# Top-64 attention: four tiles' final counts move from ScalarE to VectorE, and unsure rows are settled two score copies later

**Profiler page.** How to read it: one execution, slowest core, us unless ns; L and a number is a source line. 1 busy time by engine, 2 the same in 40 slices (tenths; PEclk the granted TensorE clock), 3 DMA queues, 4 the chain that set the end, 5 groups by cost and what they waited for, 6 DMA issues and landing times. The chain is left out here.

```text
span 2933.0 us, 55251 instructions
## 1 busy us (share of the span) xinstructions
PE 1475.4 (50%) x9104; PEld 937.6 (32%) x9104; DVE 2348.1 (80%) x9125; ACT 2497.3 (85%) x8774; POOL 1048.7 (36%) x1493
## 2 busy tenths in 40 slices
PE   3354454555554555554555544554536445554543
PEld 2132333333333333333333322333323323333322
DVE  1688888888888788888878888887888888888873
ACT  1698997979998899998989989899889879998892
POOL 5332332333342334433334334333334234433113
PEclk8556666666666666666656666666566666666556
DMA  4333332333332334332233433232333224332111
GB/s 70 50 48 55 55 60 49 59 64 59 63 58 52 60 61 70 63 66 49 55 65 55 70 59 59 51 59 58 67 50 59 52 50 70 63 66 41 32 32 44
DMA packets 451923, 166.71 MB, mean 57 GB/s; under 512 B 245616, under 2 KB 451440, under 8 KB 451520
## 3 DMA queue, kind: packets, MB, share of 16 engines
q1 hardware_dynamic: 451136, 162.38, 31.6%
q0 software_dynamic: 384, 0.33, 0.1%
HBM read 102.57 MB, written 59.24 MB: 55 GB/s over the span
## 5 line engine op out<-in xcount | busy, mean ns | idle before, releaser
L981 ACT ACTIVATE act_junk<-score_sb,guess 128x256 int8<-128x256 f32 x3072 | 1532.7, 528 | 59.5 <-DVEq L1251 30.2
L981 ACT ACTIVATION_READ_ACCUMULATOR act_junk<-score_sb,guess 128x1 f32 x3072 | 678.2, 221 | 0.0
L1016 ACT ACTIVATE unfit<-score_sb,thr 128x256 bf16<-128x256 f32 x1024 | 434.4, 529 | 129.9 <-DVEq L1455 129.9
L769 PE MATMUL ps_s<-ks,qs 96*128 96x256 bf16 x1024 | 239.4, 360 | 544.3 <-DVE score_sb L1189 529.6
L783 PE MATMUL ps_e<-qs,ks 99*128 99x256 bf16 x1024 | 363.3, 364 | 255.7 <-ACT unfit L1016 188.6
L1189 DVE TENSOR_SCALAR_CACHE_REDUCE score_sb<-ps_s 128x256 f32<-128x256 f32 x1024 | 399.2, 413 | 41.7 <-PE ps_s L769 34.6
L804 PE MATMUL ps_o<-pT_sb,v_aug 128*32 128x256 f32 x2048 | 301.7, 523 | 172.6 <-ACT o_sb L1032 126.7
L787 PE MATMUL ps_e<-dropb,unfit 128*128 128x128 bf16 x2048 | 365.5, 278 | 0.0
L566 POOL CAST split<-proj 128x512 bf16<-128x512 f32 x64 | 39.3, 614 | 900.3 <-ACT proj L965 833.3
L1025 ACT ACTIVATE pT_sb<-ps_e 128x512 f32<-128x512 f32 x512 | 310.8, 608 | 52.9 <-PE ps_e L787 52.5
L1328 DVE TENSOR_SCALAR_CACHE_REDUCE masked<-score_sb,following 128x256 f32<-128x256 f32 x768 | 320.2, 473 | 38.4 <-DVE following L1313 14.9
(11 more groups left out here) (179 smaller groups left out, 3472.0 us busy)
## 6 DMA issues: line engine op xcount, KB each, us to landing
rows<-q_scr SPq DMA_DIRECT2D x192, 128.0 KB, 5.0
rows<-k_scr SPq DMA_DIRECT2D x192, 128.0 KB, 4.9
o_scr<-o_sb SPq DMA_DIRECT2D x128, 128.0 KB, 2.8
q_scr<-split SPq DMA_DIRECT2D x32, 384.0 KB, 2.7
k_scr<-split SPq DMA_DIRECT2D x32, 384.0 KB, 2.7
x_in<-in_x SPq DMA_DIRECT2D x32, 256.0 KB, 2.8
ctx_sb<-in_ctx SPq DMA_DIRECT2D x32, 256.0 KB, 3.0
v_scr<-proj SPq DMA_DIRECT2D x32, 256.0 KB, 5.9
```

What stands on the lines that cost most here:

```text
L769: ins = nc.tensor.matmul(ps_s[:, n % 2, jh * TOK:(jh + 1) * TOK], qs[u][0:SPLITS, h, 8 * jh:8 * jh + 8, :].rearrange("d j t -> d (j t)"), ...
L981: ins = nc.scalar.activation(act_junk[:, t % JUNK, :], score_sb[:, slot, t, :], ACT.Sign, scale=-1.0, bias=guess[slot % 2][:, r, 0, t:t + ...
L1016: ins = nc.scalar.activation(unfit[:, n % MASKS, jh, :], score_sb[:, slot, t, :], ACT.Relu, scale=-1.0, bias=thr[:, slot, t:t + 1])
```

**Old kernel.**

| what | value |
|---|---|
| median of 3 runs | 2934.9 us (2929.99 to 2935.6) |
| time of the profiled execution | 2934.91 us |
| its span | 2933.0 us |
| ScalarE (ACT) busy | 2497.3 us, 85% |
| VectorE (DVE) busy | 2348.1 us, 80% |
| TensorE (PE) busy | 1475.4 us, 50% |
| GpSimd (POOL) busy | 1048.7 us, 36% |
| from 1000 to 1092 us of the span | ACT busy 86.44 us, DVE busy 76.17 us of 92 |
| DVE and ACT in the first fortieth (73 us) of the span | 1 tenth each |
| selections of unsure tiles | 13 (104 MAX8 of line 1406, 8 for each) |

**Reference program.**

```python
x = x + tanh(g_xattn) * (topk_attention(Q, K, V, 64) @ Wo.T + bo)
#   Q from layernorm(x), K and V from ctx, 16 "heads" of width 16;
#   the reshape (b, h, s, d) gives each head 16 tokens x 16 features blocks:
#   256 queries x 256 keys per head, the 64 best keys of each query, softmax over them
x = x + tanh(g_ffn) * (fp8_gemm(layernorm(x)) + bias)
```

**Change tried.** The final counts of the narrow tiles go from ScalarE to VectorE, and the narrow tiles are masked two at a time with one instruction of 512 columns, as the wide ones are four at a time. ScalarE's `final_counts` and the semaphore `s_fc` go, and with them the rescaling of its counts and one copy of the thresholds in `final_thresholds`. `settle` stands behind the copies of the second head of round 0, where it stood ahead of them. `start_thresholds` waits for its scores' copies behind its three operations, not ahead. `evacuate_mixed` waits for the store of the mixed values (`s_od`) and no longer for the loads that follow it (`s_Om`). At the start the four weights have a buffer and a semaphore each, their transposes alternate between two PSUM tiles, most constants are set behind the first layer norm, and the small loads are issued by SyncE.

```diff
 # start
-                sp.wait_ge(s_wps, at(k))
-                sp.dma_start(w_raw, w.rearrange(...)).then_inc(s_w, 16)
+                sp.dma_start(w_raw[k], w.rearrange(...)).then_inc(s_w[k], 16)
...
-            pe.wait_ge(s_id, CONSTANTS)
+            pe.wait_ge(s_id, 6)
...
-                pe.wait_ge(s_w, 16 * (k + 1))
-                pe.wait_ge(s_wev, at(k))
+                pe.wait_ge(s_w[k], 16)
+                pe.wait_ge(s_wev, at(k - 1))
 # ScalarE
@@ guide_counts
-                        act.wait_ge(s_fc, at(4 * (i - 1) + 2 * r))
@@
-            def final_counts(i, slot, r, counted):
-                act.wait_ge(s_last, i + 1)
-                act.wait_ge(s_cnt, counted)
-                for t in NARROW[r]:
-                    ins = nc.scalar.activation(act_junk[:, t % JUNK, :], score_sb[:, slot, t, :], ACT.Sign, scale=-1.0,
-                                               bias=following[:, t, 0:1], accum_out=final_count[:, t:t + 1])
-                    ins.then_inc(s_fc, 1)
@@ evacuate_mixed
-                    act.wait_ge(s_Om, at(O_MOVES * b))
+                    act.wait_ge(s_od, at(64 * b))
 # VectorE
@@ start_thresholds
-                dve.wait_ge(s_copied, GH * i + GH)
-                carry(dve)
...
-                dve.wait_ge(s_fc, at(4 * (i - 1)))
-                carry(dve)
                 nc.vector.tensor_reduce(variance[:], gauss_sq, AX.X, ALU.add).then_inc(s_st, 1)
...
+                dve.wait_ge(s_copied, GH * i + GH)
+                carry(dve)
@@ final_tiles
+                for tiles in (WIDE[r], NARROW[r]):
+                    size = len(tiles)
...
+                    for k, t in enumerate(tiles):
+                        nc.vector.tensor_scalar(masked[:, k, :], score_sb[:, slot, t, :], following[:, t, 0:1], None,
+                                                ALU.is_gt, ALU.add, accum_out=final_count[:, t:t + 1]).then_inc(s_fin, 1)
+                    yield
+                    dve.wait_ge(s_fin, base + size)
+                    scores = score_sb[:, slot, tiles[0]:tiles[0] + size, :]
+                    nc.vector.scalar_tensor_tensor(masked[:, 0:size, :], masked[:, 0:size, :], -BIG, scores,
+                                                   ALU.mult, ALU.add).then_inc(s_fin, 1)
+                    yield
...
-                    for k, t in enumerate(narrow):
-                        nc.vector.scalar_tensor_tensor(masked[:, k, :], score_sb[:, slot, t, :], following[:, t, 0:1],
-                                                       score_sb[:, slot, t, :], ALU.is_le, ALU.mult).then_inc(s_fin, 1)
@@ final_thresholds
-                dve.wait_ge(s_fc, 4 * i + 4)
-                nc.vector.tensor_scalar(by_scalar, by_scalar, -0.5, TOK / 2, ALU.mult, ALU.add).then_inc(s_fin, 1)
...
-                nc.vector.tensor_reduce(s64[:], pick[:], AX.X, ALU.add).then_inc(s_fin, 1)
+                nc.vector.tensor_reduce(thr[:, slot, :], pick[:], AX.X, ALU.add).then_inc(s_fin, 1)
...
-                nc.vector.tensor_copy(thr[:, slot, :], s64[:]).then_inc(s_fin, 1)
@@ batch of VectorE
                         next(finals)
-                        if r == 0 and mixes:
-                            settle(i - 1, mixed)
...
                         copy(HEADS[r][1], 0)
                         copy(HEADS[r][1], 1)
+                        if r == 0 and mixes:
+                            settle(i - 1, mixed)
+                        next(finals)
                         next(finals)
```

More of the change, by code:

```diff
@@ L59 @@
 QUARTER = 4
-FINAL_BEFORE = (0, 13, 26)
+FINAL_BEFORE = (0, 14, 28)
 FINAL = 44
-PICKED = 41
-FCS = 4
+PICKED = 42
 MIX_LAG = 3
@@ L186, in build @@
         fbias_sb = masked[:, 2, :].bitcast(BF16).rearrange("p (t e) -> p t e", e=E)
-        w_raw = score_sb[:, RING - 1, 0:EC, :]
+        w_raw = [score_sb[:, RING - 1, EC * k:EC * k + EC, :] for k in range(4)]
         wT = [sb(f"wT{k}", [P, EC, E]) for k in range(4)]
@@ L223, in build @@
         s_carrier = sem("register_waits_carried")
-        s_w = sem("weights_loaded")
+        s_w = [sem(f"weight_loaded{k}") for k in range(4)]
         s_small = sem("small_loaded")
@@ L251, in build @@
         s_cnt = sem("counted_by_scalar")
-        s_fc = sem("final_counts_ready")
         s_sq = sem("keys_squared")
@@ L454, in _ @@
             for k, w in enumerate((Wq, Wk, Wv, Wo)):
-                sp.wait_ge(s_wps, at(k))
-                sp.dma_start(w_raw, w.rearrange("(c p) i -> p c i", p=P)).then_inc(s_w, 16)
+                sp.dma_start(w_raw[k], w.rearrange("(c p) i -> p c i", p=P)).then_inc(s_w[k], 16)
                 if k == 0:
                     load_front(0)
+            with nc.allow_non_contiguous_dma(reason="small vectors"):
+                for k, v in enumerate((bq, bk, bv)):
+                    sp.dma_start(b_col[:, k, :], v.rearrange("(c p) -> p c", p=P)).then_inc(s_small, 16)
+                sp.dma_start(bv_row[:], bv.rearrange("(o n) -> o n", o=1)).then_inc(s_small, 16)
+                for dst, v in ((bo_row, bo), (fb_row, fb)):
+                    sp.dma_start(dst[:], v.rearrange("(o n) -> o n", o=1).to_broadcast([P, E])).then_inc(s_small, 16)
+                for k, v in enumerate((g_x, g_f)):
+                    sp.dma_start(gates[:, k:k + 1], v.rearrange("(o n) -> o n", o=1).to_broadcast([P, 1])).then_inc(s_small, 16)
+                for k, v in enumerate((s_in, s_k)):
+                    sp.dma_start(scl[:, k:k + 1], v.rearrange("(o n) -> o n", o=1).to_broadcast([P, 1])).then_inc(s_small, 16)
+                sp.dma_start(fk_sb[:], fk.rearrange("(c p) n -> p c n", p=P)).then_inc(s_small, 16)
             load_front(1)
@@ L500, in _ @@
             nc.gpsimd.tensor_scalar(dropb[:], ident[:], -DROP, None, ALU.mult).then_inc(s_id, 1)
[L501 to L506, removed]
             nc.gpsimd.memset(half_c[:], -0.5).then_inc(s_id, 1)
-            nc.gpsimd.memset(ones_c[:], 1.0).then_inc(s_id, 1)
             nc.gpsimd.memset(ones_r[:], 1.0).then_inc(s_id, 1)
[L511 to L528, removed]
+            pool.wait_ge(s_id, 6)
             def layernorm(b, k, src, dst):
@@ L648, in _ @@
             front_layernorm(0)
+            pool.wait_ge(s_xn[0], 1)
+            for u in range(OPS):
+                pool.wait_ge(s_id, 6 + u)
+                nc.gpsimd.memset(ks[u][SPLITS:SPLITS + PARTS], -1.0).then_inc(s_id, 1)
+            pool.wait_ge(s_id, 6 + OPS)
+            for p in range(2):
+                nc.gpsimd.memset(v_aug[p][:, :, D:2 * D], 1.0).then_inc(s_id, 1)
+            nc.gpsimd.memset(ones_c[:], 1.0).then_inc(s_id, 1)
+            nc.gpsimd.memset(limits[:, 0:2, :], 0.0).then_inc(s_id, 1)
+            nc.gpsimd.memset(limits[:, 2, :], (WINDOW - 1) ** 2 + 0.5).then_inc(s_id, 1)
+            for t in range(GT):
+                nc.gpsimd.memset(numbers[:, t:t + 1], float(t + 1)).then_inc(s_id, 1)
+            for r in range(WINDOW):
+                nc.gpsimd.memset(ranks[:, r:r + 1], float(TOPK - r)).then_inc(s_id, 1)
             split_operands(0)
@@ L685, in _ @@
         def _(pe):
-            pe.wait_ge(s_id, CONSTANTS)
+            pe.wait_ge(s_id, 6)
             for k in range(4):
-                pe.wait_ge(s_w, 16 * (k + 1))
-                pe.wait_ge(s_wev, at(k))
+                pe.wait_ge(s_w[k], 16)
+                pe.wait_ge(s_wev, at(k - 1))
                 for ic in range(EC):
                     for oc in range(EC):
-                        ins = nc.tensor.transpose(ps_a[:, ic * E + oc * P:ic * E + oc * P + P],
-                                                  w_raw[:, oc, ic * P:ic * P + P], ident[:])
+                        ins = nc.tensor.transpose((ps_a, ps_b)[k % 2][:, ic * E + oc * P:ic * E + oc * P + P],
+                                                  w_raw[k][:, oc, ic * P:ic * P + P], ident[:])
                 ins.then_inc(s_wps, 1)
@@ L852, in _ @@
                     project_values(0)
+            pe.wait_ge(s_id, CONSTANTS)
             pe.wait_ge(s_pd, 2)
@@ L945, in _ @@
                 act.wait_ge(s_wps, k + 1)
-                nc.scalar.copy(wT[k][:].rearrange("p c e -> p (c e)"), ps_a[:]).then_inc(s_wev, 1)
+                nc.scalar.copy(wT[k][:].rearrange("p c e -> p (c e)"), (ps_a, ps_b)[k % 2][:]).then_inc(s_wev, 1)
             act.wait_ge(s_small, 16 * 11)
@@ L1046, in _ @@
             act.wait_ge(s_init, 3)
-            act.wait_ge(s_id, CONSTANTS)
             for b in range(2):
@@ L1077, in batch @@
                             evacuate_mixed(b - 1, g, r)
-                        if NARROW[r]:
-                            final_counts(2 * b + g, 2 * p + g, r, GT * (GUIDES * (2 * b + g + 1) + (r + 1 if guided else 0)))
                         if mixes:
@@ L1094, in batch @@
                             evacuate_ffn(b - 3)
+            act.wait_ge(s_id, CONSTANTS)
             evacuate_moments(0)
@@ L1139, in _ @@
             front_moments(0)
-            dve.wait_ge(s_id, CONSTANTS)
+            dve.wait_ge(s_id, 6)
```

(53 more changed lines are left out.)

**Outcome.** The edit saved 3.6% of the run time.

The changed kernel takes 2826.2 us (2823.33 to 2831.91, 4 runs) against 2934.0 us before, measured on the same chip: a ratio of 0.9637, 95% interval 0.9619 to 0.9655, or 108 us less. The profiled execution has a span of 2823.5 us.

What follows compares the result with a forecast made beforehand. ScalarE and VectorE pace the kernel together, ScalarE tighter: 2935 - 132 - 45 - 8 = 2750 us, against VectorE's 2705 us. Some 30 us of longer settling waits lead to about 2785 us, 2720 to 2860 in 8 cases of 10.

Steps and rivals of the forecast that it cites:

- The two moved waits: ScalarE's 64.5 us wait for the denominators' loads loses some 45 us; VectorE's 40.5 us wait for its last copy goes.
- the shorter start: Start of the kernel: gets shorter by some 8 us, taken off both engines' paces.
- the later settling: ScalarE's 16 waits for the selection, 129.9 us: `settle` comes two copies later, each grows about 2 us, some 30 us.
- ScalarE's relief counted in full: ScalarE's 256 final counts go: 131.7 us off its pace, nothing given for overlapping accumulator reads.
- VectorE's pace of 2705 us: Time if VectorE alone paced the kernel: 2935 - 182 - 40 - 8 = 2705 us.
- the groups with unsure tiles: Groups where ScalarE already waits for the selection, 129.9 us in 16 waits; said to stay as long as they are.
- VectorE's balance of zero: VectorE gains 107 us counting and 81 us masking, loses 173 us; the 15 us more about paid back by dropped operations.
- VectorE's wait for the counts: VectorE stands 182 us at the count the guess needs; all 182 us taken off its pace.
- The way to the other side: Loop paced by VectorE's chain, not ScalarE's counts: ScalarE's saving turns idle, about 2955 us; slower given chance 0.05.

**Why the prediction was right, and which of its terms were not.**

The forecast was 2785 us with a range of 2720 to 2860 us; measured were 2826.2 us, 41 us more. The direction, the main cause and the range were right. That the number came so near is in part luck, since large errors ran against each other. The counts taken off ScalarE were priced at 132 us and were worth 63, which is 69 us too much. The two moved waits were priced at 45 us and were worth 17 to 29. Against that, the shorter start and the later settling were priced at a loss of 22 us together (8 us won, 30 us lost) and brought 15 us: the kernel with all changes but the two waits took 15 us less by the ratios than the kernel with the moved counts alone. The sum itself, 2750 and 30, is 2780 us, and nothing stood behind the last 5 us.

One uncertainty goes through all comparisons with the changed kernel. Its profiled execution selects 12 tiles afresh, and the kernel before and all others that were traced select 13; that is about 12 us, and why is not known. Where an amount is given as a span of two numbers, the smaller one allows for it.

**The cause.** The main cause of the gain is that ScalarE, the busier of two engines that hand a search back and forth in every round, lost its 256 final counts. Moved alone into the kernel before, with the paired maskings that belong to them, they take 63 us off (2870.0 us against 2931.8 us), and both of these kernels select 13 tiles. Put back on ScalarE in the changed kernel, they add 45 to 57 us. The same passes given to ScalarE as spare work, with VectorE's part left as changed, add 52 to 64 us, so it is ScalarE's load and not VectorE's new way of masking. The rest of the gain is 17 to 29 us for the two moved waits and 15 us for start and settling.

**ScalarE's relief counted in full.** The prediction took ScalarE's 131.7 us of final counts off the time and let VectorE's pace of 2705 us be a floor far enough below. This is the term that was off by most. ScalarE's busy time fell by 123 us, but the counts were worth 63 us in the kernel before and 45 to 57 us in the changed one: about half of what ScalarE is spared is hidden, because waits elsewhere in the loop grow with it. The prediction did say that two engines so near each other don't both run without waits, which is right in kind, and put no amount on it beside the groups with unsure tiles. It also took the two for further apart than they were: ScalarE busy 94% and VectorE 83% came from a window of 92 us, and over 1500 us of the same trace it is 89% and 84%.

**VectorE's balance of zero.** The counting passes were priced well: 0.42 us each, and 1024 of them took 431.4 us. The masking of two tiles was taken as half of the masking of four, 0.64 us; it took 0.88 us on average, 113 us in all and not 81. VectorE's busy time rose by 36 us, not by zero. What that cost depends on the load of ScalarE. With ScalarE at its old load, the kernel with VectorE's new work took 7 us longer than the kernel without it, within the uncertainty, though VectorE was busy 71 us longer. In the changed kernel, 112 us of further passes on VectorE cost 69 to 81 us.

**VectorE's wait for the counts.** In VectorE's pace all 182 us were taken to be free to go. 131.3 us of them stayed: a guess needs all sixteen counts, and in the changed kernel ScalarE in turn stands 45 us for VectorE's guesses and 207.5 us for the settling.

**The two moved waits.** They were read as 45 us of ScalarE's path and 40 us of VectorE's. Both vanished from the trace. With both put back the trace had 104 us of them, and the kernel took only 17 to 29 us longer.

**The start.** Estimated at 8 us; ScalarE's first count comes at 71.6 us and not at 90.6 us, so it is 19 us. The estimate had no row beneath it, though the timeline of the start showed the weights fetched one by one, the fourth transposed at 30.6 us. It is now transposed at 8.8 us, its transfer no longer waiting for the third one's transposes.

**The later settling.** It was priced as a loss of 30 us. ScalarE's wait for it did grow, from 129.9 us in 16 waits to 207.5 us in 39, more than the forecast. But with the settling alone put back early the kernel took 2830.8 us, 7 us more by the ratios, or some 5 us less once the missing selection is allowed for. The wait was then 158.1 us, so 49 us and more of waiting were worth 5 us at most, and what was saved mostly came up again at the value projection (61.8 us and not 31.6) and at the guesses. The loss of 30 us is not there; whether there is a small one is open.

**The way to the other side,** a loop paced by VectorE from the start (2955 us), is refuted by the counts moved alone: 63 us faster, with VectorE 38 us busier.

**The sum of the parts.** 63 us for the counts, 15 us for start and settling and 17 to 29 us for the waits are 95 to 107 us, and with the missing selection 107 us in either case; measured are 108 us. This is no test of the parts, since each of these kernels is the base of the next. The start can be read apart: with it, the first start of the thresholds comes at 64.2 us and without it at 81.6 us, 17 us, and these two traces are still 15 to 19 us apart at every later group's start. So the start is nearly all of the 15 us, and the later settling next to nothing.

**One rule beside it.** The Trainium skill, page "Perfetto Trace Analysis", section "Identifying the Most-Contended Engine", says to take the engine of highest occupancy and to work on that first. Here the trace agrees for the choice of the engine (ScalarE, 85% before), and it shows how far the rule carries: once VectorE is level, at 84% each, a microsecond on either is worth less than one (52 to 64 us for 123 us on ScalarE, 69 to 81 us for 112 us on VectorE).

**What to carry to other kernels.**

When two engines alternate in a loop, moving work from the busier to the other can pay for much less than the moved time: here about half, with the two at 89% and 84% before and level after. Forecast the amount from both engines' busy share in a long steady window, not from the busier one's alone and not from a short piece. The length of a wait says little of its worth until one knows where its engine would wait next: here 104 us of waits were worth 17 to 29 us, and 49 us of another 5 us at most. Price a new instruction by its own form: here half the columns took 0.69 us against 1.21 us even undisturbed, and 0.88 us on average where another engine's work stretched it. And count the work that depends on data in both traces before taking a difference: one fresh selection was worth 12 us here, more than one of the effects that were sought.

**What the runs showed of the hardware that was not expected.**

The masking of two tiles (both inputs and the output in SBUF, 512 columns of float32) takes 0.69 us or much more, and what makes the difference is GpSimd. Two of them from the timeline of the changed kernel (start, length), the first with no GpSimd instruction beside it:

```profile
1050.71 0.69 DVE L1323 SCALAR_TENSOR_TENSOR masked<-masked,score_sb 128x512 f32<-128x512 f32 x1
```

```profile
1183.78 1.26 POOL L606 TENSOR_TENSOR attT<-attT,recT 128x512 f32<-128x512 f32 x1
1183.89 0.08 DVE L1318 DVE_READ_ACCUMULATOR masked<-score_sb,following 128x1 f32 x1
1184.01 1.57 DVE L1323 SCALAR_TENSOR_TENSOR masked<-masked,score_sb 128x512 f32<-128x512 f32 x1
```

The second begins at 1184.01 us, while GpSimd's multiplication runs until 1185.04 us, and ends at 1185.58 us, 0.54 us behind it: most of its 0.69 us of work came only then. Of the 118 such maskings between 200 and 2700 us, the 61 that no GpSimd instruction overlapped took 0.69 us each, and the 57 others had a median of 1.02 us and went up to 1.76 us. 56 of these 57 began while a GpSimd instruction was running, and every one of them ended 0.54 to 0.55 us behind it; the one that began first took 0.69 us. The counting passes, with one SBUF input each, kept their 0.47 us: their mean is 473 ns before and 472 ns after, and the 601 that a GpSimd instruction overlapped have it too (470 ns).

The Trainium skill, page "SBUF — State Buffer", section "SBUF: two separate sides", says that VectorE's instructions with two SBUF inputs and GpSimd's that read SBUF take one pair of ports in turn, the first to start holding it for the whole instruction. This trace agrees: the masking above ended 0.54 us after GpSimd's instruction and not 0.69 us after its own start, and the one that began ahead of GpSimd's instruction was not held up. It is why the mean of the new masking was 0.88 us.

Two instructions of VectorE also overlap in the rows: the final counts start 0.40 us apart and last 0.47 us, so a price taken from the mean length of a row (473 ns before) is too high by the overlap, and busy time divided by the number (0.42 us) is the better one.
